# The order of the two score computations of each pair on TensorE, in causal attention beside a mixture of experts

## What was changed

In each round of the loop the next group's scores are put ahead of the exponentials' arguments. Nothing else is touched: the instructions and the semaphores with their values are the same.

```diff
             for q in range(LAST_AT + 2):
                 n, p = divmod(q, PAIRS)
+                if score_pair_at(q):
+                    score_pair(*score_pair_at(q))
                 if n < NG - 1:
                     prob_pair(n, p)
                 elif n < NG:
                     prob_singles(n, p)
-                if score_pair_at(q):
-                    score_pair(*score_pair_at(q))
                 if q in Q1_MAKE_AT:
```

## What the kernel has to compute

```python
xn = layernorm(x)                                   # x: 2 x 1024 x 128
q = rope(xn @ Wq + bq)                              # 16 heads of 8
k = rope(xn @ Wk + bk); v = xn @ Wv + bv            # 4 groups of 8, each serves 4 heads
scores = where(causal, q @ k.T / sqrt(8), -inf)     # 1024 x 1024 a head
attn = softmax(scores) @ v
out = x + (attn @ Wo + bo) + moe(xn)
# moe: 8 experts, the best 2 of each token, h = silu(g) * v, weighted sum of h @ W3 + b3
```

## The kernel as it stood

| quantity | value |
|---|---|
| median of three runs | 370.86 us (369.5 to 372.87) |
| profiled execution, its own time | 370.98 us |
| its span in the trace | 369.3 us |
| mean granted TensorE clock | 0.884 |
| PE busy | 299.5 us (81%) |
| DVE busy | 291.3 us (79%) |
| ACT busy | 225.3 us (61%) |
| POOL busy | 180.8 us (49%) |
| chain that ended last | PE 57%, DVE 21%, ACT 8%, issue 8%, DMA 4% |

### Profiler output for the unedited kernel

One profiled execution on the slowest core, in us unless ns is written; L12 is line 12 of the kernel. 1 busy time (PEld: TensorE's weight loads), 2 busy tenths in 40 slices (PEclk: granted clock), 3 DMA queues, 4 the chain that ended last, 5 costly groups with the idle time before them and its releaser, 6 DMA issues.

```text
span 369.3 us, 7819 instructions
## 1 busy us (share of the span) xinstructions
PE 299.5 (81%) x2315; PEld 146.2 (40%) x2315; DVE 291.3 (79%) x972; ACT 225.3 (61%) x499; POOL 180.8 (49%) x282
## 2 busy tenths in 40 slices
PE   0895434988755998999899989998999899978874
PEld 0461201642111344555445535553555355522422
DVE  3787899767786789888998897989888988840682
ACT  1563001135474587688867877887788587878751
POOL 9100317515773234376648664756585468555020
PEclk9985555559986799899999998999999899999989
DMA  8997321500152604163425441634364233001721
GB/s 251 235 167 206 97 76 51 160 24 14 59 161 77 189 1 116 53 180 96 136 68 175 122 131 54 187 103 121 100 185 121 61 118 100 18 18 51 194 74 39
DMA packets 39008, 40.54 MB, mean 110 GB/s; under 512 B 4949, under 2 KB 29013, under 8 KB 38839
## 3 DMA queue, kind: packets, MB, share of 16 engines
q1 hardware_dynamic: 36455, 35.29, 36.4%
q0 software_dynamic: 2272, 4.67, 3.8%
q10 hardware_dynamic: 240, 0.08, 0.2%
HBM read 27.61 MB, written 12.23 MB: 108 GB/s over the span
## 4 chain that ended last, share of the span: by engine, by line
PE 57%; DVE 21%; ACT 8%; issue 8%; DMA 4%; POOL 1%; SPq 1%; POOLq 0%; DVEq 0%; ACTq 0%
PE bank L1271 12%; PE bank L1294 11%; PE bank L1233 9%; PE bank L1206 8%; ACT pt L711 6%; DVE junk L840 4%; PE bank L1312 4%; DVE mx_a L843 4%; PE bank L1335 2%; DVE xs L914 2%; PE bank L1281 2%; PE bank L1374 2%; DMA y_second<-outputs_by_token 1%; DVE pt L840 1%; DMA xs<-in_x 1%
## 5 line engine op out<-in xcount | busy, mean ns | idle before, releaser
L711 ACT ACTIVATE pt<-bank 128x512 f32<-128x512 f32 x288 | 156.0, 596 | 68.3 <-PE bank L1233 57.0
L840 DVE CUSTOM_DVE_ANT_0 junk<-bank,cn 128x128 f32<-128x128 f32 (+2 forms) x224 | 97.4, 486 | 15.5 <-PE bank L1206 14.5
L843 DVE TENSOR_REDUCE mx_a<-bank 128x1 f32<-128x512 f32 x128 | 82.6, 681 | 7.5 <-PE bank L1206 6.6
L1271 PE MATMUL bank<-pt,vt 128*32 128x512 f32 (+3 forms) x768 | 84.6, 530 | 2.7 <-ACT o_t L715 1.9
L582 POOL TENSOR_SCALAR_AFFINE_SELECT pt<-pt 128x512 f32<-128x512 f32 x64 | 40.5, 644 | 85.1 <-ACT pt L711 84.5
L1206 PE MATMUL bank<-ks,qs 48*128 48x512 bf16 (+3 forms) x384 | 62.7, 367 | 20.6 <-DVE mx_a L843 14.0
L1233 PE MATMUL bank<-qs,ks 51*128 51x512 bf16 (+3 forms) x336 | 51.7, 347 | 18.1 <-ACT pt L711 17.6
L1294 PE MATMUL bank<-xg_t,w_up 128*128 128x128 f32 x312 | 46.6, 294 | 0.0
L592 POOL TENSOR_TENSOR h_part<-th,wv 128x256 f32<-128x256 f32 x39 | 28.2, 723 | 36.2 <-ACT th L730 35.9
L1233 PEld LDWEIGHTS bank<-qs,ks 51*128 51x128 bf16 x336 | 13.0, 95 | 80.2 <-ACT pt L711 64.7
L1294 PEld LDWEIGHTS bank<-xg_t,w_up 128*128 128x128 f32 x312 | 39.2, 197 | 10.8 <-issue 10.8
(11 more groups left out here) (143 smaller groups left out, 309.0 us busy)
## 6 DMA issues: line engine op xcount, KB each, us to landing
w_up<-in_wa SPq DMA_DIRECT2D x39, 258.0 KB, 2.6
w_down<-in_wd SPq DMA_DIRECT2D x39, 128.0 KB, 2.6
q_rows<-q_part SPq DMA_DIRECT2D x12, 256.0 KB, 7.9
qs<-q_rows SPq DMA_DIRECT2D x14, 192.0 KB
xg<-rows_by_expert SPq DMA_DIRECT2D x13, 193.5 KB, 3.4
rows_by_expert<-blank SPq DMA_DIRECT2D x3, 645.0 KB, 17.6
cn<-in_const SPq DMA_DIRECT2D x1, 1796.0 KB, 11.1
ks<-k_rows SPq DMA_DIRECT2D x14, 96.0 KB
```

Of the source, the lines that this page charges most:

```text
L711: nc.scalar.activation(pt[:, g % 4, at:at + 512], p_bank(n, u)[:, :], ACT.Exp).then_inc(exp_done, 1)
L840: ins = dve.tensor_tensor_reduce(left[:, c:c + w], src, cnc("mask")[:, 512 - w:512], 1.0, MASKED, ALU.add, ALU.max, dst)
L843: ins = dve.tensor_reduce(dst, src, AX_X, ALU.max)
L1271: mm = pe.matmul(o_bank[32 * h:32 * (h + 1), t0 - 512 * x:t0 - 512 * x + w], vt[:, n, j, :], pt[:, (n * STEPS + s) % 4, at:at + w], start= ...
```

## Measured

Slower: a run takes 2.0% more time than it did.

The changed kernel takes 377.51 us (median; 377.08 to 380.03) against 370.18 us before (368.53 to 372.87) in the same series: a ratio of 1.0205, 95% interval 1.0127 to 1.0283, or 7.3 us more. Its profiled execution took 377.42 us with a span of 375.7 us, 6.4 us more than before. The 7.3 us may be too few: at a mean granted clock of 0.889 to 0.890 three executions of the changed kernel took 377.08 to 377.6 us, and one of the kernel before, in a later series, took 366.49 us at 0.892. The changed kernel was not run in that series, so this stays open.

A forecast was written before the change was run, and what follows sets the result against it. The prediction took TensorE, busy 28.39 of 30 us, to bound the kernel where the change acts. Its terms, -2 + 4 + 1 - 1 = +2 us, gave 372.9 us, with a range of 365 to 380 us.

The forecast's parts named there:

- no difference that matters: Whole kernel: likeliest outcome, a time within 1% of the kernel before, chance 0.38.
- the sign of the sum: Whole kernel: the four terms together make it slower, +2 us; slower by over 1% had chance 0.36.
- +4 us: Pair behind each turn of the maxima: arguments come some 0.6 us or more later behind waiting scores, in seven such pairs.
- +1 us: Other waits of scores for VectorE, 3.2 us with the turns' waits: cost little, since TensorE is late after heavy rounds.
- No work is removed: Loop: same work between successive arguments, so no change where TensorE or the ring sets the pace; 5.6 us exponential waits stay.
- -2 us: VectorE's gate: other work starts ahead of 0.39 us of scores, so a third of 5.9 us waiting is saved.
- -1 us: Scores' waits for VectorE: scores sent earlier are also read earlier, shortening these waits by 1 us.

## Looking back

### Why the prediction was right in its direction and wrong in its terms

The main cause of the 7.3 us: with the scores ahead, the arguments of the exponentials stand behind the scores' wait for VectorE's reading of the ring. Between 118 and 318 us that wait grew from 3.6 to 18.2 us on TensorE. About half of it (10.5 of 20.2 us in the six middle groups, 1 to 6) falls in rounds 4, 6, 9, 11 and 13, the second behind an expert visit, which is a round with the products of one expert tile; there VectorE reads late because its part of the expert's gate (a product with what ScalarE makes of g, so it waits for ScalarE) comes first. By the intervals between the first exponentials of successive rounds, these five rounds cost 10.5 us, and rounds 4 to 13 together 7.8 us.

The prediction had forecast 372.9 us, a range of 365 to 380 us, and "no difference that matters" as likeliest; the time was 377.51 us. That it lies in the range owes much to the width of the range, and the sign of the sum owes something to luck: the +4 us that carried it did not come in the total, and the term that did the damage had been put at +1 us.

- **No work is removed, and rounds at the pace of TensorE or of the exponentials do not move.** Right where nothing waits for VectorE: rounds 2, 3, 7 and 8 have the same intervals in both kernels (1.63, 2.02, 1.62 and 2.02 us). The equal order holds there, and a cost of TensorE's order by itself, which would be in every round, does not show. But it was held to be the rule for all but a few rounds. TensorE's waits for the exponentials, 5.6 us, were said to stay, and they gave way to longer waits at the scores.
- **-2 us, because the expert products reach the gate sooner.** Wrong in the wait it was priced by: VectorE's wait for the gate grew from 5.9 to 12.9 us. The products did come sooner: ScalarE waited 0.2 us for them where it had waited 10.9 us (whole span), and VectorE's part of the gate began 1.69 us behind the round's first exponential where it had been 2.17 us (medians, visit of round 11), though at 2.12 us in both kernels for the visits of rounds 2 and 7. VectorE was ready for it sooner still. Rounds 5, 10 and 12, each directly behind a visit, became 2.7 us shorter in all; whether the sooner products did that was not separated.
- **+4 us for the pair behind each turn of the maxima** (a transposition that takes one bank of the ring). The mechanism was right: that interval grew from 1.56 to 2.47 us in the median, 4.5 us over the six middle groups. But rounds 15 and 16 became 4.4 us shorter (16 from 2.68 to 2.15 us), so that rounds 14 to 17 cost 0.4 us in all. With the old order put back in this round alone the kernel took 377.04 us, beside 366.62 us for the kernel before in the same series: the wait moved to the following round, from 2.38 to 3.32 us.
- **+1 us for all other waits of the scores for VectorE, "after a heavy round PE is late anyway".** This is the step that failed: the term measured 10.5 us in rounds 4, 6, 9, 11 and 13, and 7.8 us with the rounds between them. The heavy round ends with an expert product, and in the kernel before the round behind it is often a short one (1.57 to 1.63 us from its first exponential to that of the next). In it VectorE first does its part of the gate and then its first reading. In two such rounds read in the trace that reading ended 1.40 and 1.73 us behind the arguments; the scores started 0.15 us behind that and the next arguments 0.22 us behind the scores, 1.77 and 2.10 us in all, where 1.56 and 1.57 us had been enough before. The waits had been counted where they cost little, as TensorE's idle time before the scores in the old order; what mattered was when the reading ends against when the exponentials end.
- **-1 us, because scores sent earlier are read earlier.** In part: VectorE's waits for scores between 118 and 318 us fell from 10.9 to 6.9 us. But it then stood waiting for the gate, and behind a visit its reading did not start earlier behind the arguments, so the waits of the scores, which this was to shorten, did not shorten.

What shows the cause: with VectorE reading only half of the scores, the new order still took 354.47 us against 348.41 us for the old, so a lighter load alone did not end the loss; in that trace VectorE sat idle for 1.99 us ahead of its part of the gate and was late with the reading all the same. With the half reading put ahead of that part, the new order took 353.43 us and the old 355.92 us, and the new order's intervals of rounds 4, 9 and 11 fell from 1.98, 1.90 and 1.90 us to 1.63, 1.62 and 1.62 us, with TensorE's order unchanged. Against half reading alone the old order lost 7.5 us by this and the new one gained only 1.0 us, so the closeness of the two totals alone would prove little. Putting the old order back only in the second rounds behind expert visits took 375.84 us, in the series with 366.62 us, and recovered nothing beyond doubt: the intervals of rounds 4, 6, 9 and 11 went back to 1.56 to 1.63 us, and others grew by 0.19 to 0.40 us, as two score pairs then lie between two pairs of arguments. So the cause is shown by the intervals of single rounds and not by a total that was recovered. How the 7.3 us divides between VectorE's load and the place of the gate with full reading stays open. The first group was 3.3 us shorter in the profiled execution of the new order, which hid a part of the 9.5 us that the six middle groups lost; why it was shorter stays open too.

### What to carry to other kernels

In a loop on an in-order engine, moving one of two blocks past the other leaves the work between repeats unchanged, so ask instead which semaphore each block waits for and what then stands behind it: put first the block whose input is ready first in the short rounds, not on average. For each kind of round, set the time at which the one wait ends beside the time at which the other ends; idle time that a wait shows in the old order tells little of what it costs in front of the critical block. A late step repaired in one round alone may only move its wait to the next, so judge by the sum over a period.

### What the runs showed of the hardware

Taking half of VectorE's reading away gave 18 us (366.62 to 348.41 us), although VectorE was not the busiest engine of the loop (25.76 of 30 us, TensorE 28.39). Much of the gain lies ahead of the loop: in the profiled executions, which are 25.2 us apart in their spans, the first exponential came at 68.3 us for 77.4 us, and in the first 114 us of the kernel before VectorE was busy for 89.9 us and TensorE for 70.6 us. The granted clock has no visible share in the 18 us: on that chip it was 0.892 to 0.911 with half reading, and 0.901 to 0.911 in the kernel before, but for its slowest execution (0.869, 371.39 us).
